# Two of eighteen sampling columns interpolated densely in every sub-block, and the turned row hats copied by ScalarE

## The chip, the cores and the metric

One core of a Trainium2 chip runs the whole network. The number that is compared is the device time of one execution in microseconds (us); of the kernel before there are two executions, 8801.63 and 8805.16, with the median 8803.4. TensorE is called PE here, VectorE DVE, ScalarE ACT, GpSimd POOL and SyncE SP.

## The reference

The input is `x`, 8 images of 56 x 56 pixels with 128 channels, all float32. Layer 0 is a deformable convolution block, layer 1 an additive attention over all 3136 tokens of an image with a routed expert layer behind it. Cut to what matters here:

```python
xp = x @ w_in + b_in
h = gelu(bn(depthwise_conv3x3(x) + dw_b))
offset = h @ w_off + b_off                    # 4 groups x 9 taps x 2
mask = softmax(h @ w_msk + b_msk, axis=taps)
def corner(yf, xf, wgt):                      # bilinear sampling of the padded 58 x 58 image
    valid = (yf >= 0) & (yf < H) & (xf >= 0) & (xf < W)
    v = img[clip(yf) * W + clip(xf)]
    return v * (wgt * valid)[..., None]
samp = corner(y0, x0, ...) + corner(y0, x0 + 1, ...) + corner(y0 + 1, x0, ...) + corner(y0 + 1, x0 + 1, ...)
y = einsum('nghwpc,nhwgp->nhwgc', samp, mask) @ w_out + b_out
x = x + gamma1 * layer_norm(y, ...)
x = x + gamma2 * layer_norm(gelu(x @ w_fc1 + b_fc1) @ w_fc2 + b_fc2, ...)
# layer 1
t = tanh(f[:, :, None, :] + g[:, None, :, :] + b1)      # every pair of tokens, 16 features
e = exp(einsum('bija,a->bij', t, w2) + b2) * strictly_lower_triangle
t = tokens + (e / e.sum(-1)) @ layer_norm(tokens)
out = t + routed_experts(layer_norm(t))                  # 64 experts, 8 tokens each
```

## The kernel before

**Work per image.** An image is cut into 7 bands of 8 rows, 49 sub-blocks of 64 pixels (7 to a band) and 25 attention blocks of 128 tokens. The 128 partitions hold, for a sub-block, its 64 pixels twice: each half has two of the four channel groups. So a sub-block has 2 x 9 = 18 sampling columns (`SAMPLES`). One column of 128 samples is fetched by one indirect DMA that POOL issues (L1380): it takes a 2 x 2 patch of 32 channels for each partition out of a table of patches in device memory. DVE multiplies the fetched columns by the four corner weights (step "weigh", L1620, three columns to an instruction) and sums them (step "sample", L1629). The fetched columns lie in four slots, `gather_slot(t)`; POOL may fill the slot of sub-block t when DVE has summed the sub-block that used it last, four sub-blocks earlier (three near the end of the image), by the semaphore `sampled`.

**Dense columns.** The last column or the last two of a sub-block are not fetched. `TWO_SLOTS = 1, 3` says in which slots it is two: the sub-blocks in slots 1 and 3, 13 + 10 = 23 of 49, fetch 16 columns (`gathered_columns`), the other 26 fetch 17. That is 810 fetches to an image and 23 x 2 + 26 = 72 dense columns (`NEARS`, `NNEAR`), which go in 36 pairs (`NHAT`). A dense column is interpolated from the whole image: DVE makes the hat function of the row distance, times a selector of one of four 14-wide spans of the image's columns (step "rows", L1578 to L1592, both columns of a pair in one go; it writes `hat`); PE turns it into `side_ps` (step "hat", L2052, four transposes); DVE copies it to `hatT` (step "hat", L1593 to L1598); for each of the two columns PE multiplies it with the map of the image (step "near", L2060, into `side_ps`), and DVE multiplies by the column hat and sums over 15 places (step "near", L1599 to L1609) into the last column of the slot. `hat`, `hatT`, `off_row` and `off_col` are single buffers, so a pair is one chain: rows, hat, copy, near, near.

**One bank for many.** `side_ps` is one bank of PSUM. The steps image_in, project_in, patches, conv, offsets, hat, near, route and logits of PE all write it, each only after the last one was read; PE waits for this in `side_free` (L1985). After "conv" the reader is ACT, in all other steps it is DVE, whose reads count up the semaphore `side_read`.

**Other work of the engines.** ACT takes tanh of every token pair (step "unit", 128 x w in one instruction, L1938), exp of the scores (L1948), and the Gelu of conv and MLP (L1913, L1923). PE also sums the scores (L2128) and makes the weighted values (L2157). DVE also has the layer norms (L1431 to L1468) and the copies of turned weights (L1697).

**Order.** Every engine runs a fixed list of steps; a step waits on semaphores where it needs another engine. The list is written out by a planner at build time: `needs()` has the dependencies, `due_times()` with the table `SHIFT` a priority for each kind of step, `LASTS` the assumed duration of each, and `simulate` picks on each idle engine the ready step that is due first. The result of `list_schedule` is one repeating period with steps of three neighbouring images, run as the body of a loop (`walk`). The first image has an order of its own (`first_order`), and so has the last with the expert layer of all images mixed in (`last_order`, `LATE_SHIFT`). In the last image all 18 columns are fetched from the sub-block `full` on (`columns`, L1122), and no dense step is run for them.

```python
TWO_SLOTS = 1, 3
SIDE_READER = {"conv": "act"}
```

## Time and profile before

| | |
|---|---|
| median of two executions | 8803.4 us |
| the profiled execution's own time | 8798.16 us |
| its span, first to last instruction | 8796.3 us |
| PE busy | 6909.1 us (79%) |
| DVE busy | 6651.2 us (76%) |
| ACT busy | 6757.9 us (77%) |
| POOL busy | 6354.8 us (72%), 6546 indirect DMAs |
| mean granted clock of PE | 0.918 |

"Busy" is the time in which an instruction of the engine runs. The idle time before an instruction is put down to what ended it: another engine (a name and a line; "DVEq L1399" is the drain behind a DVE step), a DMA, or "issue", where the profile shows nothing that was waited for. Idle times of 0.15 us or less are not put down to anything, but they are in the idle sum of a group. Windows are given in us from the start of the span.

### The profile page before, as it was taken

Reading aid. Unit: us, or ns where it says so; the run is one execution under the profiler, and the core shown is the slowest. Engines: PE = TensorE matmul, PEld = TensorE weight load, DVE = VectorE, ACT = ScalarE, POOL = GpSimd, SP = SyncE. Lnnn points to the kernel's source line nnn. Section 1 sums busy time; section 2 is a strip of 40 time slices with the busy share of each in tenths; the row PEclk is TensorE's granted clock in tenths of the full one; section 3 lists DMA queues with packets and bytes.
Section 4 is the critical chain, followed back from the end, with each engine's and each line's share of the span. In section 5 each row is a group of like instructions: output and inputs, shape, how many; then the busy total and the mean of one; then the engine's idle time right before and its main releaser. Section 6 shows DMA issues by size and latency. Waiting matters only on the chain.

```text
span 8796.3 us, 163541 instructions
## 1 busy us (share of the span) xinstructions
PE 6909.1 (79%) x50045; PEld 3461.2 (39%) x50045; DVE 6651.2 (76%) x18037; ACT 6757.9 (77%) x8222; POOL 6354.8 (72%) x6550
## 2 busy tenths in 40 slices
PE   5678878788777888778887788878887787767787
PEld 2333433434333333334334343343433333434444
DVE  6778877888778877788777887788877887776553
ACT  1358977788877888788977888768887788878992
POOL 4777777777777777777777777777777777777740
PEclk8789989899999999999998999989999999988997
DMA  3222222222222222222222222222222223335545
GB/s 90 61 79 74 61 61 61 81 70 61 63 68 78 65 63 61 72 80 60 63 60 79 75 62 61 61 83 67 62 63 69 78 64 70 106 101 168 143 125 183
DMA packets 554156, 693.05 MB, mean 79 GB/s; under 512 B 254400, under 2 KB 368960, under 8 KB 551136
## 3 DMA queue, kind: packets, MB, share of 16 engines
q0 software_dynamic: 209472, 429.42, 18.7%
q1 hardware_dynamic: 343808, 252.97, 10.2%
q8 instruction: 426, 6.98, 0.3%
q14 instruction: 450, 3.69, 0.1%
HBM read 568.99 MB, written 112.84 MB: 78 GB/s over the span
## 4 chain that ended last, share of the span: by engine, by line
POOL 38%; DVE 20%; issue 18%; PE 8%; ACT 7%; DVEq 7%; DMA 2%; SPq 0%; POOLq 0%; ACTq 0%
POOL pool_mem L1380 38%; DVEq L1399 6%; ACT tanh L1938 6%; DVE pool_mem L1620 3%; PE side_ps L2068 2%; PE score_ps L2128 2%; DVE y L1629 2%; DVE pool_mem L1607 1%; DVE hat L1602 1%; DVE bst L1446 1%; DVE expoT L1697 1%; DVE near_one L1438 1%; DVE pool_mem L1501 1%; PE side_ps L2038 1%; DVE hat L1589 1%
## 5 line engine op out<-in xcount | busy, mean ns | idle before, releaser
L1938 ACT ACTIVATE tanh<-key_rep,query 128x896 f32<-128x896 f32 (+7 forms) x6400 | 5539.3, 951 | 1131.2 <-DVEq L1399 582.0
L1380 POOL DMA_INDIRECT pool_mem<-patches_odd,pool_mem x3306 | 3214.0, 972 | 1034.3 <-issue 1002.6
L1380 POOL DMA_INDIRECT pool_mem<-patches_even,pool_mem x3240 | 3140.6, 969 | 1092.2 <-issue 978.2
L2128 PE MATMUL score_ps<-tanh,score_w 128*32 128x512 f32 (+3 forms) x24320 | 2680.0, 549 | 383.5 <-ACT tanh L1938 378.4
L2128 PEld LDWEIGHTS score_ps<-tanh,score_w 128*32 128x32 f32 x24320 | 692.4, 113 | 1803.0 <-issue 1140.4
L1620 DVE TENSOR_TENSOR pool_mem<-pool_mem 128x384 f32<-128x384 f32 (+2 forms) x2352 | 1070.2, 524 | 217.1 <-DMA pool_mem<-patches_even,pool_mem 107.5
L2068 PE MATMUL side_ps<-near_map,hatT 112*64 112x480 f32 x4080 | 1051.3, 638 | 202.0 <-DVEq L1399 180.8
L1629 DVE TENSOR_REDUCE y<-pool_mem 128x64 f32<-128x2304 f32 x392 | 999.0, 2548 | 30.8 <-issue 9.9
L2157 PE MATMUL value_ps<-values,expoT 128*128 128x129 f32 (+1 forms) x5200 | 784.9, 292 | 59.4 <-DVE expoT L1697 54.0
L2157 PEld LDWEIGHTS value_ps<-values,expoT 128*128 128x128 f32 (+1 forms) x5200 | 685.4, 199 | 174.3 <-DVE expoT L1697 105.4
L1697 DVE COPY expoT<-turn_ps 128x512 f32<-128x512 f32 (+4 forms) x800 | 456.1, 571 | 172.7 <-issue 100.7
L2007 PE MATMUL turn_ps<-ident,expo 128*128 128x128 f32 (+1 forms) x2632 | 465.0, 292 | 112.9 <-DVE expoT L1697 49.8
L2068 PEld LDWEIGHTS side_ps<-near_map,hatT 112*64 112x64 f32 x4080 | 294.7, 148 | 654.0 <-issue 636.0
L1948 ACT ACTIVATE expo<-score_ps,tiny 128x896 f32<-128x896 f32 (+9 forms) x416 | 382.9, 920 | 156.8 <-PE score_ps L2128 151.2
L1602 DVE TENSOR_TENSOR hat<-side_ps,off_col 128x480 f32<-128x480 f32 x510 | 333.2, 653 | 164.2 <-PE side_ps L2068 137.7
L2007 PEld LDWEIGHTS turn_ps<-ident,expo 128*128 128x128 f32 (+1 forms) x2632 | 313.4, 149 | 314.9 <-issue 149.8
L2038 PE MATMUL side_ps<-pool_mem,early 128*128 128x448 f32 x1008 | 408.2, 560 | 32.9 <-DVEq L1399 32.8
L1607 DVE TENSOR_REDUCE pool_mem<-hat 128x32 f32<-128x480 f32 x510 | 333.8, 655 | 60.9 <-issue 1.4
L1948 ACT ACT_TABLE_LOAD x196 | 251.5, 1283 | 138.1 <-PE score_ps L2128 134.6
L1923 ACT ACTIVATE hid<-chain_ps,b_hid 128x128 f32<-128x128 f32 (+1 forms) x800 | 227.0, 366 | 111.2 <-PE chain_ps L2097 109.4
L2007 PE MATMUL side_ps<-ident,hat 128*112 128x128 f32 x1020 | 191.9, 304 | 151.1 <-DVEq L1399 142.6
L2104 PE MATMUL chain_ps<-w_fc,hid 128*128 128x128 f32 (+1 forms) x1600 | 236.9, 293 | 80.1 <-ACT hid L1923 79.5
(192 smaller groups left out, 7394.9 us busy)
## 6 DMA issues: line engine op xcount, KB each, us to landing
pool_mem<-in_weight SPq DMA_DIRECT2D x64, 1024.0 KB, 9.1
pool_mem<-patches_odd,pool_mem POOLq DMA_INDIRECT x3306
pool_mem<-patches_even,pool_mem POOLq DMA_INDIRECT x3240
patches_even<-pool_mem SPq DMA_DIRECT2D x104, 256.0 KB, 2.0
patches_odd<-pool_mem SPq DMA_DIRECT2D x104, 256.0 KB
pool_mem<-in_x SPq DMA_DIRECT2D x56, 224.0 KB
x_tok<-in_x SPq DMA_DIRECT2D x192, 64.0 KB
x_d<-x SPq DMA_DIRECT2D x192, 64.0 KB
```

The source lines that it names most:

```text
L1380: pool.indirect_dma_start(gathered[:, b, j * 4 * CG:(j + 1) * 4 * CG], None, patches_flat[int(odd)], bass.IndirectOffsetOnAxis(ap=index[:, ...
L1399: return v.drain()
L1620: v.tensor_tensor(part, part, weight[:, lo:hi].unsqueeze(2) .to_broadcast([P, hi - lo, CG, 4]), ALU.mult)
L1629: v.tensor_reduce(y[:, i // 2 % 2, b].rearrange("p (g c) -> p g c", c=CG), product.rearrange("p (g t) c k -> p g c t k", g=2), AX_XY, ALU. ...
L1697: last = v.tensor_copy(expoT[:rows_, pi % 2, z[0]:z[1], :r], turn_ps[:rows_, z[0]:z[1], :r])
L1938: nc.scalar.activation(tanh[:, TANH_AT[ui][0]:TANH_AT[ui][1]], key_rep[:, lo:lo + w], ACT.Tanh, bias=query[:, col:col + 1]).then_inc(tanh_ ...
L1948: nc.scalar.activation(expo[:r, ci % 2, :w], score_ps[:r, ci % 2, :w], ACT.Exp, bias=tiny[:r, 2:3])\
L2007: return mm(out, src, ident[:r, :r], is_transpose=True, start=True, stop=True)
L2038: last = mm(side_ps[:, :BAND], taps[:, t], x_pad[:, i * BAND_ROWS + dy:(i + 1) * BAND_ROWS + dy, dx:dx + W], start=t == 0, stop=t == TAPS - 1)
L2068: last = mm(side_ps[h * SUB:(h + 1) * SUB, :CG * WINDOW], hatT[:HALF_ROWS, b, part, h * SUB:(h + 1) * SUB], near_map[:HALF_ROWS, h, part], ...
L2128: last = mm(score_ps[32 * col:32 * col + 32, ci % 2, lo:hi], score_w[:, place], tanh[:, TANH_AT[ui][0] + lo:TANH_AT[ui][0] + hi], start=pl ...
L2157: last = mm(value_ps[:r, :C + 1], expoT[:wj, pi % 2, z, :r], values[:wj, value_place(odd, j)], start=j == 0, stop=j == k)
```

## The change

All four slots are in `TWO_SLOTS`: every sub-block fetches 16 columns and has two dense ones. The step "hat" after PE's transposes moves from DVE to ACT: ACT waits for the transposes and for the last "near" of PE that read `hatT`, and copies 112 x 512 elements out of `side_ps`. PE waits on `hat_copied` before it writes `side_ps` again, as it does for "conv". `off_row` and `off_col` become two parts of one tensor `off`, and the step "rows" does its second and third operation on both parts at once, so that it has five instructions and not seven. The planner gets new numbers in `SHIFT`, a copy on ACT that needs no switch of tables, an earlier release of the bank for "near" and "offsets" (`SIDE_READ`), and for the last image the true count of columns to a sub-block (`whole`) in place of a mean.

```diff
@@ -188,7 +188,7 @@
-TWO_SLOTS = 1, 3
+TWO_SLOTS = 0, 1, 2, 3
...
@@ -252,11 +252,11 @@
 TENSOR_HANDOFF = 0.1
 STRETCH = {'pe': 1.0669, 'act': 1.0220, 'dve': 1.0077}
 SHIFT = {
-    "offsets": -1.517, "finish": -0.573, "x_in": -0.522, "mlp_out": 0.71, "score": 2.637, "rows": 0.223,
...
-    "mask": 1.236, "mix": -0.07,
...
@@ -275,15 +275,16 @@
 SIDE = ("image_in", "project_in", "patches", "conv", "offsets", "route", "logits", "hat", "near") + LATE_SIDE
-SIDE_READER = {"conv": "act"}
+SIDE_READER = {"conv": "act", "hat": "act"}
 FIRST = ("image_in", "project_in", "patches")
+SIDE_READ = {"near": .8, "offsets": .85}
...
     ("dve", "image_in"): .7, ("dve", "project_in"): .7, ("dve", "patches"): .8, ("dve", "offsets"): 4.7, ("dve", "weights"): 4.0,
-    ("dve", "rows"): 2.0, ("pe", "hat"): .9, ("dve", "hat"): .8, ("pe", "near"): 1.3, ("dve", "near"): 1.4,
+    ("dve", "rows"): 1.75, ("pe", "hat"): .9, ("act", "hat"): .75, ("pe", "near"): 1.3, ("dve", "near"): 1.4,
...
@@ -410,10 +411,10 @@
         out["dve", ("rows", p)] = [at(0, "dve", "weights", pair_of(p)[-1][0] // BAND_SUBS),
                                    before("dve", "near", 2 * p, NNEAR)]
         out["pe", ("hat", p)] = [at(0, "dve", "rows", p)]
-        out["dve", ("hat", p)] = [at(0, "pe", "hat", p)]
+        out["act", ("hat", p)] = [at(0, "pe", "hat", p), before("pe", "near", 2 * p, NNEAR)]
     for i, (t, a) in enumerate(NEARS):
         last = last_user(t)
-        out["pe", ("near", i)] = [at(0, "dve", "hat", i // 2), at(0, "sp", "map_in")]
+        out["pe", ("near", i)] = [at(0, "act", "hat", i // 2), at(0, "sp", "map_in")]
         out["dve", ("near", i)] = [at(0, "pe", "near", i), at(int(last < 0), "dve", "sample", last % NSUB)]
     for t in range(NSUB):
@@ -516,6 +517,9 @@
         nonlocal serial
+        if step[0] in SIDE_READ and engine == "dve" and at + SIDE_READ[step[0]] > 0:
+            events.append((at + SIDE_READ[step[0]], serial, "side", engine, n, step))
+            serial += 1
...
@@ -556,7 +560,9 @@
             times[n, e, step] = now
             busy[e] = True
             end = now + lasts(e, step) * stretch.get(e, 1)
-            if e == "act" and step[0] != "unit" and table != (step[0] in ("conv", "hidden", "e_gelu", "l_gelu")):
+            if e == "pool" and whole is not None and n == whole[0] and step[1] >= whole[1]:
+                end = now + SAMPLES * GATHER_US
+            if e == "act" and step[0] not in ("unit", "hat") and table != (step[0] in ("conv", "hidden", "e_gelu", "l_gelu")):
                 table = not table
                 end += TABLE_US
             begin(n, e, step, now, end)
@@ -565,6 +571,9 @@
         now, _, what, e, n, step = event
+        if what == "side":
+            side_free = True
+            continue
...
@@ -573,7 +582,7 @@
                 banks[bank_of[n, step]] = True
-        elif step[0] in SIDE and e == SIDE_READER.get(step[0], "dve"):
+        elif step[0] in SIDE and step[0] not in SIDE_READ and e == SIDE_READER.get(step[0], "dve"):
...
@@ -780,7 +789,7 @@
     todo += [(images - 1, e, s) for e, s in late]
-    return in_order(simulate(need, due_of, todo, [x for x in at if x[3] < 0], stretch={"pool": SAMPLES / (NEAR_AT + .5)}))
+    return in_order(simulate(need, due_of, todo, [x for x in at if x[3] < 0], whole=(images - 1, full)))
...
@@ -890,8 +899,8 @@
         beyond = sb("beyond", [P, BAND_SUBS * NEAR, SPANS + 1])
-        off_row = sb("off_row", [P, 2, H])
-        off_col = sb("off_col", [P, 2, WINDOW])
+        off = sb("off", [P, 2, H + WINDOW])
+        off_row, off_col = off[:, :, :H], off[:, :, H:]
...
@@ -1106,9 +1115,10 @@
         schedule = list_schedule()
 
-        side_uses_of = {age: sum(a == age and step[0] in SIDE and step[0] != "conv"
+        side_uses_of = {age: sum(a == age and step[0] in SIDE and step[0] not in SIDE_READER
                                  for a, step in order_of("pe", schedule)) for age in (-1, 0, 1)}
-        last_conv_of_period = [(age, step[1]) for age, step in order_of("pe", schedule) if step[0] == "conv"][-1]
+        last_of_period = {kind: [(age, step[1]) for age, step in order_of("pe", schedule) if step[0] == kind][-1]
+                          for kind in SIDE_READER}
 
@@ -1580,22 +1590,14 @@
                     v.tensor_tensor(off_col[:, :m], near_x[:, subs].unsqueeze(2).to_broadcast([P, m, WINDOW]),
                                     window_at[:, None, :].to_broadcast([P, m, WINDOW]), ALU.subtract)
                     settle()
-                    v.scalar_tensor_tensor(off_row[:, :m], off_row[:, :m], -1.0, off_row[:, :m], ALU.mult, ALU.min)
-                    v.scalar_tensor_tensor(off_col[:, :m], off_col[:, :m], -1.0, off_col[:, :m], ALU.mult, ALU.min)
-                    settle()
-                    v.tensor_scalar(off_row[:, :m], off_row[:, :m], -1.0, 1.0, ALU.max, ALU.add)
-                    v.tensor_scalar(off_col[:, :m], off_col[:, :m], -1.0, 1.0, ALU.max, ALU.add)
+                    v.scalar_tensor_tensor(off[:, :m], off[:, :m], -1.0, off[:, :m], ALU.mult, ALU.min)
+                    settle()
+                    v.tensor_scalar(off[:, :m], off[:, :m], -1.0, 1.0, ALU.max, ALU.add)
                     settle()
                     v.tensor_tensor(hat[:, :m * SPANS * H].rearrange("p (z b r) -> p z b r", b=SPANS, r=H),
                                     off_row[:, :m].unsqueeze(2).to_broadcast([P, m, SPANS, H]),
                                     near_span[:, subs].unsqueeze(3).to_broadcast([P, m, SPANS, H]), ALU.mult)
                     settle().then_inc(rows_ready.sem, 1)
-                elif what == "hat":
-                    m = len(pair_of(i))
-                    wait(hat_turned, n, i)
-                    v.tensor_copy(hatT[:HALF_ROWS, :m].rearrange("p z b r -> p (z b r)"), side_ps[:HALF_ROWS, :2 * P * m])\
-                        .then_inc(hat_copied.sem, 1)
-                    settle().then_inc(side_read, 1)
                 elif what == "near":
                     wait(near_done, n, i)
                     part = hat[:].rearrange("p (c x) -> p c x", x=WINDOW)
@@ -1912,6 +1914,13 @@
                     wait(params_done, n, i - 1)
                     nc.scalar.activation(h_band[:], side_ps[:, :BAND], ACT.Gelu, bias=bn[:, 1:2], scale=bn[:, 0:1])\
                         .then_inc(h_ready.sem, 1)
+                elif what == "hat":
+                    m = len(pair_of(i))
+                    wait(hat_turned, n, i)
+
+                    wait(near_done, n, 2 * i - 1)
+                    nc.scalar.copy(hatT[:HALF_ROWS, :m].rearrange("p z b r -> p (z b r)"), side_ps[:HALF_ROWS, :2 * P * m])\
+                        .then_inc(hat_copied.sem, 1)
                 elif what == "offsets":
                     wait(mask_shifted, n, i)
                     nc.scalar.activation(mask[:], mask[:], ACT.Exp).then_inc(mask_exp.sem, 1)
@@ -1977,15 +1986,17 @@
             earlier_uses = []
-            last_conv = []
+            last_by_act = {}
 
             def wait(ln, image, i):
                 pe.wait_ge(ln.sem, ln.after(image, i))
 
             def side_free():
 
-                if last_conv:
-                    wait(h_ready, *last_conv.pop())
+                if "conv" in last_by_act:
+                    wait(h_ready, *last_by_act.pop("conv"))
+                if "hat" in last_by_act:
+                    wait(hat_copied, *last_by_act.pop("hat"))
                 if side_uses or not (isinstance(earlier_uses[-1], int) and earlier_uses[-1] == 0):
                     pe.wait_ge(side_read, earlier_uses[-1] + len(side_uses))
@@ -2040,7 +2051,7 @@
                     side_uses.pop()
-                    last_conv.append((n, i))
+                    last_by_act["conv"] = n, i
...
@@ -2057,6 +2068,8 @@
                         last = turn(side_ps[:HALF_ROWS, z * P:(z + 1) * P], hat[:, z * HALF_ROWS:(z + 1) * HALF_ROWS],
                                     P, HALF_ROWS)
                     last.then_inc(hat_turned.sem, 1)
+                    side_uses.pop()
+                    last_by_act["hat"] = n, i
                 elif what == "near":
                     side_free()
                     wait(hat_copied, n, i // 2)
...
```

## Rows read from the trace of the kernel before

**Rows 1.** Groups of instructions by line, of POOL, whole run: busy us, mean ns, idle before.

```profile
L1380 POOL DMA_INDIRECT pool_mem<-patches_odd,pool_mem x3306 | 3214.0, 972 | 1034.3 <-issue 1002.6 <-DVE y L1629 31.7
L1380 POOL DMA_INDIRECT pool_mem<-patches_even,pool_mem x3240 | 3140.6, 969 | 1092.2 <-issue 978.2 <-DVEq L1399 71.6 <-DVE y L1629 42.4
```

**Rows 2.** Waits of POOL, whole run: us in total, times, longest us.

```profile
POOL pool_mem L1380 <- issue: 1980.8, 6500, 0.3
POOL pool_mem L1380 <- DVE y L1629: 74.1, 45, 13.7
```

**Rows 3.** Windows cut at each image's first fetch: length, then busy us by engine.

```profile
core 0: us, PE busy (x) PEld busy (x) DVE busy (x) ACT busy (x) POOL busy (x), PEclk, DMA share, GB/s
72.00:1118.40 1046.40, 767.47 (x4985) 373.18 (x4984) 808.41 (x2228) 628.23 (x803) 786.17 (x811) 0.85 0.26 67
1118.40:2154.80 1036.40, 817.44 (x5762) 400.26 (x5764) 812.64 (x2205) 798.29 (x976) 788.08 (x810) 0.92 0.26 67
2154.80:3193.80 1039.00, 830.91 (x6050) 405.10 (x6051) 826.66 (x2267) 843.42 (x1027) 786.69 (x810) 0.95 0.26 68
3193.80:4236.80 1043.00, 831.93 (x6020) 407.20 (x6022) 823.59 (x2257) 839.97 (x1023) 786.68 (x810) 0.94 0.26 67
...
7358.40:8481.50 1123.10, 858.17 (x7018) 462.89 (x7019) 753.61 (x1961) 966.52 (x1152) 852.48 (x876) 0.90 0.43 120
8481.50:8796.30 314.80, 250.12 (x1925) 152.65 (x1925) 107.23 (x252) 151.37 (x170) 0.02 (x1) 0.83 0.55 177
```

**Rows 4.** Waits of DVE in the window 3193.8 to 4236.8.

```profile
DVE pool_mem L1620 <- DMA pool_mem<-patches_odd,pool_mem: 22.1, 8, 8.1
DVE hat L1602 <- PE side_ps L2068: 18.3, 13, 3.0
DVE expoT L1697 <- issue: 14.1, 55, 0.3
```

**Rows 5.** Groups of DVE by line and shape, window 3193.8 to 4236.8.

```profile
L1607 DVE TENSOR_REDUCE pool_mem<-hat 128x32 f32<-128x480 f32 x72 | 47.1, 655 | 8.8 <-issue 0.5
L1602 DVE TENSOR_TENSOR hat<-side_ps,off_col 128x480 f32<-128x480 f32 x72 | 47.0, 653 | 22.3 <-PE side_ps L2068 18.3 <-issue 1.7
L1596 DVE COPY hatT<-side_ps 112x512 f32<-112x512 f32 x36 | 24.8, 688 | 3.5 <-issue 1.6
...
L1620 DVE TENSOR_TENSOR pool_mem<-pool_mem 128x256 f32<-128x256 f32 x26 | 10.9, 418 | 0.0
...
L1620 DVE TENSOR_TENSOR pool_mem<-pool_mem 128x128 f32<-128x128 f32 x23 | 6.5, 285 | 0.0
```

**Rows 6.** DVE in order of time, one step "rows": start us, duration us.

```profile
3614.69 0.28 DVE L1578 TENSOR_TENSOR off_row<-near_y,ruler 128x112 f32<-128x112 f32 x1
...
3615.15 0.28 DVE L1583 SCALAR_TENSOR_TENSOR off_row<-off_row 128x112 f32<-128x112 f32 x1
3615.34 0.18 DVE L1584 SCALAR_TENSOR_TENSOR off_col<-off_col 128x30 f32<-128x30 f32 x1
3615.60 0.32 DVE L1586 TENSOR_SCALAR off_row<-off_row 128x112 f32<-128x112 f32 x1
3615.74 0.21 DVE L1587 TENSOR_SCALAR off_col<-off_col 128x30 f32<-128x30 f32 x1
3616.02 0.62 DVE L1589 TENSOR_TENSOR hat<-off_row,near_span 128x448 f32<-128x448 f32 x1
```

**Rows 7.** Groups of PE by line and shape, window 3193.8 to 4236.8.

```profile
L2068 PE MATMUL side_ps<-near_map,hatT 112*64 112x480 f32 x576 | 147.5, 634 | 24.3 <-DVEq L1399 21.5 <-DMA near_map<-map_d 2.7
...
L2007 PE MATMUL side_ps<-ident,hat 128*112 128x128 f32 x144 | 26.4, 297 | 19.5 <-DVEq L1399 18.5 <-ACT pool_mem L1913 0.9
```

**Rows 8.** Groups of ACT by line and shape, window 3193.8 to 4236.8.

```profile
L1938 ACT ACTIVATE tanh<-key_rep,query 128x896 f32<-128x896 f32 x223 | 211.4, 1032 | 14.8 <-PE score_ps L2128 9.1 <-DVEq L1399 5.6
...
L1948 ACT ACT_TABLE_LOAD x25 | 32.1, 1283 | 21.5 <-PE score_ps L2128 21.3
...
L1923 ACT ACTIVATE hid<-chain_ps,b_hid 128x128 f32<-128x128 f32 x96 | 27.4, 368 | 13.4 <-PE chain_ps L2097 13.2
...
L1913 ACT ACTIVATE pool_mem<-side_ps,early 128x448 f32<-128x448 f32 x7 | 5.1, 725 | 9.3 <-PE side_ps L2038 9.3
```

More of the change, by code:

```diff
@@ L254 @@
 SHIFT = {
-    "offsets": -1.517, "finish": -0.573, "x_in": -0.522, "mlp_out": 0.71, "score": 2.637, "rows": 0.223,
-    "exp": -0.038, "turn_mid": -0.322, "logits": 0.116, "turn_norm": -1.205, "weights": 1.763, "keys": -0.237,
-    "weigh": 0.788, "image_in": 0.775, "hidden": -1.934, "route": -0.364, "project_in": -2.424, "unit": 2.119,
-    "norm2": 2.678, "norm": 0.238, "hat": -0.262, "turn": 0.53, "values": -0.001, "patches": -0.369, "conv": 0.843,
-    "mask": 1.236, "mix": -0.07,
+    "conv": 0.057, "exp": -0.038, "finish": 1.516, "hat": 0.146, "hidden": -2.201, "image_in": 0.775, "keys": -0.58,
+    "logits": 0.116, "mask": 1.32, "mix": -0.07, "mlp_out": 0.641, "norm": 0.238, "norm2": 3.717, "offsets": -1.774,
+    "patches": 1.45, "project_in": -2.424, "route": -0.364, "rows": 0.223, "score": 1.034, "turn": -0.67,
+    "turn_mid": -0.322, "turn_norm": -1.205, "unit": 2.119, "values": -0.001, "weigh": 2.042, "weights": 1.638,
+    "x_in": -0.522,
 }
@@ L492, in needs, with simulate @@
     return out
-def simulate(need, due, todo, earlier=(), early=(), stretch={}, release=None):
+def simulate(need, due, todo, earlier=(), early=(), stretch={}, release=None, whole=None):
     waiting, users = {}, {}
@@ L1402, in _ @@
                        mid_copied, norm_ready, norm_copied, keys_copied, masked, exp_copied, x2_ready, ln2_ready,
-                       ln2_copied, logits_copied, rows_ready, hat_copied):
+                       ln2_copied, logits_copied, rows_ready):
                 v.sem_inc(ln.sem, ln.lead)
@@ L1900, in _ @@
         def _(act):
-            for ln in (h_ready, mask_exp, gelu_done, tanh_done, exp_done):
+            for ln in (hat_copied, h_ready, mask_exp, gelu_done, tanh_done, exp_done):
                 nc.scalar.sem_inc(ln.sem, ln.lead)
@@ L2177, in begin @@
                 side_uses.clear()
-                last_conv.clear()
+                last_by_act.clear()
                 if isinstance(n, int) and n == 0:
@@ L2183, in begin @@
                     earlier_uses.append(n * sum(side_uses_of.values()) + (side_uses_of[-1] - side_uses_of[1]))
-                    age, i = last_conv_of_period
-                    last_conv.append((n - 1 - age, i))
+                    for kind, (age, i) in last_of_period.items():
+                        last_by_act[kind] = n - 1 - age, i
             def expert_hidden(bank, first, s):
```

## Prediction

> **What bounds the kernel now.** I read in this order: the groups of POOL, the waits of POOL, the windows cut at each image's first fetch, then for one steady image the waits of DVE and the groups of DVE, PE and ACT.
>
> The groups of POOL show 3306 + 3240 = 6546 indirect DMAs [rows 1]; the waits show that between them POOL loses 1980.8 us to nothing but issue, and only 74.1 us to DVE ("sample" late, so a slot not free) [rows 2]. So one fetch costs (3214.0 + 3140.6 + 1980.8) / 6546 = 1.273 us, and from the first fetch at 72 to the last at 8481.5 POOL does nothing else. POOL's 72% of busy time is the least of the four engines, and yet it sets the pace: 810 x 1.273 = 1031.4 us of the (7358.4 - 2154.8) / 5 = 1040.7 us that images 2 to 6 take each [rows 3].
>
> The reader is to see that DVE is close behind. In the image from 3193.8 it is busy 823.6 of 1043.0 us [rows 3]. Of the 219.4 idle us, 22.1 are waits for fetched data, 34.6 waits for PE (eleven rows, the largest is shown) and 2.0 for ACT [rows 4]. The other 160.7 have no one to blame: drains between dependent instructions, and short gaps in front of a step whose semaphore is long up, like the 55 of 0.25 us before the copies of L1697. They come with the instructions. So DVE needs 823.6 + 160.7 = 984 us an image. PE is busy 832 and ACT 840 [rows 3].
>
> **The change part by part, per image.**
>
> POOL: 49 x 16 = 784 fetches and not 810, 26 fewer: -33.1 us, to 998 us. In the first seven images 182 fetches go, 231.8 us. In the last image nothing goes but a fetch or two ahead of `full` (876 of 882 are made now [rows 3]): -2 us.
>
> DVE, dense columns: 98 and not 72, 26 more "near" steps. One is 0.653 + 0.655 us, with (22.3 - 18.3 + 8.8) / 72 = 0.178 of idle time that is no wait [rows 5]: 1.486 us, +38.6.
>
> DVE, rows: 49 pairs and not 36. One step runs from 3614.69 to 3616.64, with its last drain 2.03 us [rows 6]. Between 3615.15 and 3616.02 lie four instructions, 0.87 us; two with 142 elements take their place. The 30-wide and the 112-wide one differ by 0.10 us (0.18 and 0.28) over 82 elements, so 142 is 0.31, and the second, with a scalar, about 0.27; with a drain of 0.07 each 0.72. The step is then 1.88 us: 49 x 1.88 - 36 x 2.03 = +19.0.
>
> DVE, hat: 36 copies go, (24.8 + 3.5) / 36 = 0.786 us each [rows 5]: -28.3.
>
> DVE, weigh: the sixth instruction of 26 sub-blocks shrinks from 256 to 128 elements, 0.418 to 0.285 us [rows 5]: -3.5.
>
> DVE in sum: +25.8 us, 984 to 1010 us. **That is 12 us more than POOL's 998.** The copies move away and the steps get shorter, but 26 more dense columns cost more than both give back.
>
> ACT: 49 copies of 112 x 512 out of PSUM. No row has a copy on ACT. The nearest are its activations out of PSUM: 128 x 448 in 0.725 us, 128 x 128 in 0.368 [rows 8], so 0.0011 us an element and 0.80 us for 512. From below, the DVE copy's 0.688 [rows 5]; from above a copy with a table load ahead of it and one behind it, 0.80 + 2 x 1.283 = 3.4 us [rows 8]. I take 0.80: the tanh rows carry no load of their own though exp stands between them, so loads come between some functions only, and a copy is the plainest. +39 us, 840 to 879, and 130 us still free. The Trainium skill (ScalarE: Activation LUTs, Table sets) has the copy in every set, so that it never needs a load; no row here shows that.
>
> PE: 26 more "near", 147.5 / 72 = 2.05 us each, and 13 more "hat", 26.4 / 36 = 0.73 [rows 7]: +62.8 us, 832 to 895. PE's idle time was 211 us an image and would be about 135.
>
> Waits: what is late next is DVE. With DVE behind, POOL's data has landed when DVE comes, so of the 22 us for data I keep 2 (bounds 0 and 22). Of the 36.6 us for PE and ACT I keep 18: DVE arrives later than its partners, but 18.3 of them are DVE waiting for "near", a pair of steps that follow closely, and there are 36% more of these. The bounds are 0 and 36.6 + 18.3 x 26 / 72 = 43. POOL now waits for slots some 30 us an image, which costs nothing. The added wait of ACT for `near_done` is on a step that PE did before the transposes, so it costs nothing; but behind a copy that is late for its transposes stand the tanh steps of ACT, and behind a late copy stand PE's next use of `side_ps` and its scores.
>
> Sum: images 2 to 6 take 1010 + 20 = 1030 us and not 1040.7, five times -10.7 = -53. In images 0 and 1 DVE is busy 15 and 11 us less [rows 3], so it needs about 995 and 999; image 1 with 20 of waits is 1019 for 1036.4, -17. Image 0 has more waits at its start; I take 1028 for 1046.4, -18. The last image and the 314.8 us behind it stay but for the -2. That is -90 on the profiled execution's 8798.2 us: 8708. The median shown is 5 us above that execution: **8713 us**, a gain of 1.0%.
>
> **The rivals.**
>
> (A) The forecast, DVE takes over as the bound; with waits between 10 and 30 us an image, 8640 to 8790. Chance 0.55.
>
> (B) POOL keeps the pace. The new order, with the bank's release planned at the point where it happens, lets DVE's waits vanish, and gaps that I count as DVE's need give way. Then all fetches saved are time saved: 8803 - 232 - 2 = 8569. For it speaks that DVE's excess over POOL is only 12 us of 1010, hardly more than my error over a hundred kinds of instructions; against it that DVE would have to run without one wait, with PE at 895 and ACT at 879 of 998. 8560 to 8640, chance 0.17. The Trainium skill (Perfetto Trace Analysis, Identifying the Most-Contended Engine) calls occupancy a fair measure for VectorE: by it DVE goes from 79% to about 84% of an image, has room, and B would hold. The trace disagrees: 161 of the 219 idle us have no releaser.
>
> (C) The turned hats come late. The copy stands in ACT's fixed list among tanh steps of 1.03 us [rows 8], where DVE was at hand before; a copy late by part of a tanh holds PE's two "near", and DVE waits for them. Each 0.1 us that a pair costs DVE beyond the forecast is 49 x 7 x 0.1 = 34 us. From 0.26 us the kernel is no faster, from 0.8 us it is slower by 2%. At half a tanh, 0.5 us: 8885. For it: DVE's largest wait for PE is already this one [rows 4], and ACT itself waits on others for 200 us an image and so drifts against the plan. Against: DVE as the bound is the one that is late. 8803 to 9060, chance 0.24.
>
> (D) The copy needs tables: 49 x 3.4 = 165 us more on ACT, 1005 us an image before its own waits, of which half would keep it above 1090: 9100 and more. Chance 0.04.
>
> **How the numbers follow.** The time is A's. 8600 to 8880 leaves out the lower half of B (0.08) and the upper half of C with D (0.12). What a measurement can tell from no change is about 2%, 176 us: faster means below 8627, which is nearly all of B and a corner of A, 0.17; slower means above 8979, a fifth of C, and D, 0.08; the rest is 0.75.
>
> **What would show it.** POOL's fetches are 6362 or so, and its waits for DVE rise from 74 to some 200 us: A. If they stay under 100 us, B. In a steady image DVE is busy about 840 us, with waits of 20: A; waits for "near" above 40 us with ACT's copies in front of them: C. The copies last 0.8 us with no more table loads than now, else D. DVE's "rows" without two instructions should be 1.88 us long. I would be wrong outright if the last image or what lies behind it moved by more than 20 us, which I take as unchanged, or if DVE's need, busy plus unblamed idle time, came out far from 1010.

## The result, and the profile after

The changed kernel takes 8999.9 us (8997.57 to 9002.2, two executions) where the kernel before took 8803.4: 1.0227 times as long, 95% interval 1.0197 to 1.0256. That is longer clear of the noise, and outside the forecast range; whether it is slower by 2% is not settled, since the interval begins at 1.0197. The profiled execution has a span of 8995.5 us.

Windows of the changed kernel cut at each image's first fetch (columns as in [rows 3]):

```profile
72.50:1102.80 1030.30, 797.28 (x5170) 383.46 (x5168) 820.74 (x2205) 645.26 (x844) 762.20 (x785) 0.88 0.26 66
1102.80:2172.70 1069.90, 876.99 (x6143) 423.87 (x6147) 838.19 (x2244) 844.58 (x1045) 760.75 (x784) 0.93 0.24 64
2172.70:3247.90 1075.20, 890.57 (x6296) 428.95 (x6300) 847.51 (x2271) 865.30 (x1072) 766.49 (x784) 0.94 0.24 64
3247.90:4319.70 1071.80, 886.52 (x6296) 428.22 (x6300) 846.41 (x2270) 865.90 (x1072) 759.91 (x784) 0.94 0.24 64
...
7545.40:8679.40 1134.00, 872.18 (x7040) 465.48 (x7040) 762.20 (x1974) 962.61 (x1149) 847.13 (x874) 0.90 0.43 120
8679.40:8995.50 316.10, 247.28 (x1873) 149.66 (x1873) 103.64 (x240) 142.87 (x162) 0.00 (x0) 0.79 0.55 175
```

Images 2 to 6 take (7545.4 - 2172.7) / 5 = 1074.5 us each, against 1040.7 [rows 3]: +169 us. Image 1 is 33.5 us longer, image 0 is 16.1 us shorter, the last image 10.9 us longer; the rest is about as before. The loss is in the repeating period.

Waits of POOL, whole run of the changed kernel:

```profile
POOL pool_mem L1390 <- issue: 1921.9, 6260, 13.0
POOL pool_mem L1390 <- DVE y L1631: 498.3, 101, 20.9
```

Against [rows 2] the fetches that were saved are gone (6362 are left), and POOL stands 424 us longer for want of a free slot. In image 3 of the changed kernel DVE is busy 846.4 of 1071.8 us. Its groups and waits there, window 3247.9 to 4319.7, are these (the answers to [rows 4, 5]):

```profile
L1609 DVE TENSOR_REDUCE pool_mem<-hat 128x32 f32<-128x480 f32 x98 | 64.2, 655 | 11.5
L1604 DVE TENSOR_TENSOR hat<-side_ps,off 128x480 f32<-128x480 f32 x98 | 64.1, 654 | 36.1 <-PE side_ps L2081 30.6 <-issue 2.8
...
L1622 DVE TENSOR_TENSOR pool_mem<-pool_mem 128x128 f32<-128x128 f32 x49 | 13.9, 284 | 0.0
```

```profile
DVE hat L1604 <- PE side_ps L2081: 30.6, 23, 8.2
DVE pool_mem L1622 <- DMA pool_mem<-patches_odd,pool_mem: 17.9, 6, 5.9
DVE expoT L1699 <- issue: 13.1, 50, 0.6
DVE expoT L1699 <- PE turn_ps L2018: 6.8, 5, 3.1
```

One step "rows" in order of time (start, duration), the answer to [rows 6]:

```profile
4037.76 0.28 DVE L1588 TENSOR_TENSOR off<-near_y,ruler 128x112 f32<-128x112 f32 x1
...
4038.21 0.34 DVE L1593 SCALAR_TENSOR_TENSOR off<-off 128x142 f32<-128x142 f32 x1
4038.63 0.23 DVE L1595 TENSOR_SCALAR off<-off 128x142 f32<-128x142 f32 x1
4038.94 0.63 DVE L1597 TENSOR_TENSOR hat<-off,near_span 128x448 f32<-128x448 f32 x1
```

ACT and PE by group in the same window, the answers to [rows 7, 8]:

```profile
L1957 ACT ACT_TABLE_LOAD x26 | 33.4, 1283 | 24.1 <-PE score_ps L2141 23.8
L1922 ACT COPY hatT<-side_ps 112x512 f32<-112x512 f32 x49 | 28.4, 581 | 38.0 <-PE side_ps L2018 37.8
L1932 ACT ACT_TABLE_LOAD x22 | 28.2, 1283 | 5.6 <-PE chain_ps L2110 5.3
...
L1915 ACT ACT_TABLE_LOAD x6 | 7.7, 1283 | 3.3 <-PE side_ps L2049 3.2
...
L1926 ACT ACT_TABLE_LOAD x2 | 2.6, 1283 | 0.0
```

```profile
L2081 PE MATMUL side_ps<-near_map,hatT 112*64 112x480 f32 x784 | 194.3, 618 | 28.6 <-DVEq L1409 17.3 <-DMA near_map<-map_d 8.3 <-ACT hatT L1922 1.4
...
L2018 PE MATMUL side_ps<-ident,hat 128*112 128x128 f32 x196 | 37.4, 305 | 26.9 <-DVEq L1409 25.8 <-ACT pool_mem L1915 0.8
```

The durations are those of the forecast: a "near" step of DVE 1.48 us, "rows" from 4037.76 to 4039.57 and a drain, 1.89 us, PE's "near" 1.98. ACT's copy is shorter than my 0.80, 0.581 us. What is new is in the waits. Over images 2 to 6 DVE waited for "near", for fetched data and for the turned scores (L1697, later L1699), before and after:

```profile
DVE hat L1602 <- PE side_ps L2068: 84.2, 56, 3.3
...
DVE pool_mem L1620 <- DMA pool_mem<-patches_even,pool_mem: 68.9, 22, 8.1
DVE pool_mem L1620 <- DMA pool_mem<-patches_odd,pool_mem: 43.4, 15, 8.2
...
DVE expoT L1697 <- PE turn_ps L2007: 8.2, 15, 0.9
```

```profile
DVE hat L1604 <- PE side_ps L2081: 170.1, 111, 9.9
...
DVE pool_mem L1622 <- DMA pool_mem<-patches_even,pool_mem: 48.4, 17, 6.0
DVE expoT L1699 <- PE turn_ps L2018: 35.4, 24, 3.2
DVE pool_mem L1622 <- DMA pool_mem<-patches_odd,pool_mem: 34.0, 12, 5.9
```

Half of the growth for "near" stands in one place of each image. PE reads the map of the image from the single buffer `near_map`. Eight DMAs refill it (L1219) when PE has done the last "near" of the image before, and the first "near" of the new image waits for them. PE's waits for that over images 2 to 6, before and after:

```profile
PE side_ps L2068 <- DMA near_map<-map_d: 10.1, 5, 2.7
```

```profile
PE side_ps L2081 <- DMA near_map<-map_d: 45.9, 5, 10.1
```

One such place in the changed kernel, in order of time:

```profile
6475.58 13.29 SPq L1219 DMA_DIRECT2D near_map<-map_d  x8
...
6492.86 3.47 PE L2081 MATMUL side_ps<-near_map,hatT 112*64 112x480 f32 x8 [10.06 <-DMA near_map<-map_d]
...
6496.37 0.66 DVE L1604 TENSOR_TENSOR hat<-side_ps,off 128x480 f32<-128x480 f32 x1 [9.90 <-PE side_ps L2081]
```

The refill took as long before (13.19 us in the kernel before, from 6306.54), but there DVE lost only 1.4 us in all five places; in the changed kernel it waits 45.0 us in them, 9 us an image.

With each kernel's image cut into DVE's need (busy, drains, and gaps that nothing is blamed for), its waits for PE and ACT, and its waits for data, images 2 to 6 are on average 983 + 35 + 23 = 1041 us before and 1006 + 52 + 17 = 1075 us after. The sum is bookkeeping and holds for any kernel; which part counts, the experiments had to tell.

### The profile page after: what moved, and what is told of

It is laid out like the page before. It is cut to its first block, busy times and chain, and to the rows that moved or that the text cites. A ratio compares the mean times of both kernels' runs of the same rounds, so it can differ in the third digit from the quotient of the medians.

```text
span 8995.5 us, 169045 instructions
## 1 busy us (share of the span) xinstructions
PE 7278.8 (81%) x51885; PEld 3591.6 (40%) x51885; DVE 6804.3 (76%) x18102; ACT 6928.0 (77%) x8557; POOL 6186.9 (69%) x6366
## 4 chain that ended last, share of the span: by engine, by line
DVE 32%; POOL 21%; issue 15%; PE 11%; DVEq 10%; ACT 7%; DMA 2%; SPq 1%; POOLq 0%; ACTq 0%
POOL pool_mem L1390 21%; DVEq L1409 9%; ACT tanh L1947 6%; DVE pool_mem L1622 5%; PE side_ps L2081 4%; DVE y L1631 3%; DVE pool_mem L1609 3%; PE score_ps L2141 3%; DVE hat L1604 2%; DVE hat L1597 2%; DVE bst L1456 1%; DVE expoT L1699 1%; DVE pool_mem L1511 1%; DVE near_one L1448 1%; DVE ln_a L1476 1%
## 5 line engine op out<-in xcount | busy, mean ns | idle before, releaser
L1390 POOL DMA_INDIRECT pool_mem<-patches_odd,pool_mem x3226 | 3130.6, 970 | 1221.6 <-issue 970.4
L1390 POOL DMA_INDIRECT pool_mem<-patches_even,pool_mem x3136 | 3056.1, 975 | 1270.7 <-issue 951.5
L2081 PE MATMUL side_ps<-near_map,hatT 112*64 112x480 f32 x5552 | 1401.5, 627 | 233.8 <-DVEq L1409 144.5
L1622 DVE TENSOR_TENSOR pool_mem<-pool_mem 128x384 f32<-128x384 f32 (+1 forms) x2352 | 1044.5, 513 | 160.2 <-DMA pool_mem<-patches_odd,pool_mem 79.2
L2081 PEld LDWEIGHTS side_ps<-near_map,hatT 112*64 112x64 f32 x5552 | 388.9, 145 | 862.0 <-issue 839.1
L1604 DVE TENSOR_TENSOR hat<-side_ps,off 128x480 f32<-128x480 f32 x694 | 453.8, 654 | 290.7 <-PE side_ps L2081 254.8
L1699 DVE COPY expoT<-turn_ps 128x512 f32<-128x512 f32 (+4 forms) x800 | 455.6, 570 | 202.6 <-PE turn_ps L2018 101.6
L1609 DVE TENSOR_REDUCE pool_mem<-hat 128x32 f32<-128x480 f32 x694 | 454.4, 655 | 83.6 <-issue 2.8
L1922 ACT COPY hatT<-side_ps 112x512 f32<-112x512 f32 x347 | 201.6, 581 | 346.9 <-PE side_ps L2018 345.2
L2018 PE MATMUL side_ps<-ident,hat 128*112 128x128 f32 x1388 | 265.8, 307 | 217.8 <-DVEq L1409 205.5
L2018 PEld LDWEIGHTS side_ps<-ident,hat 128*112 128x112 f32 x1388 | 186.1, 140 | 349.5 <-issue 333.3
```

Of the source, the lines that this page charges most:

```text
L1390: pool.indirect_dma_start(gathered[:, b, j * 4 * CG:(j + 1) * 4 * CG], None, patches_flat[int(odd)], bass.IndirectOffsetOnAxis(ap=index[:, ...
L1604: v.tensor_tensor(part, side_ps[:, :CG * WINDOW].rearrange("p (c x) -> p c x", x=WINDOW), off_col[:, i % 2:i % 2 + 1, :].to_broadcast([P, ...
L1609: v.tensor_reduce(gathered[:, gather_slot(t), column].rearrange("p (c k) -> p c k", k=4)[:, :, 0], part, AX_X, ALU.add)
L1622: v.tensor_tensor(part, part, weight[:, lo:hi].unsqueeze(2) .to_broadcast([P, hi - lo, CG, 4]), ALU.mult)
L2018: return mm(out, src, ident[:r, :r], is_transpose=True, start=True, stop=True)
L2081: last = mm(side_ps[h * SUB:(h + 1) * SUB, :CG * WINDOW], hatT[:HALF_ROWS, b, part, h * SUB:(h + 1) * SUB], near_map[:HALF_ROWS, h, part], ...
```

## The experiments

The ratios are against executions of the kernel before on the same chip, whose medians are 8799 to 8810 us. "An image" is the mean of images 2 to 6 in the profiled execution. "Planned" is the period that the kernel's own `list_schedule` returns when the program is built. I had not used it for the forecast; it is 1048 us for the kernel before and 1077 for the changed one.

### Relief and burden in the order of the changed kernel

**s1_copy_twice**

```diff
-nc.scalar.copy(hatT..., side_ps...).then_inc(hat_copied.sem, 1)
+nc.scalar.copy(hatT..., side_ps...)
+nc.scalar.drain()
+nc.scalar.copy(hatT..., side_ps...).then_inc(hat_copied.sem, 1)
```

> The changed kernel (9000 us) in its own order, with ScalarE's copy of the turned row hats made twice (a drain between), so that each of the 343 pairs of the first seven images gets it at least 0.58 us later. Theory 'late copy' (the hats arrive late from ScalarE and VectorE waits for that): most of it is paid, 343 x 0.6 = +200 us, 9150 to 9220. Theory 'VectorE first' (VectorE's own instructions and the waits that the order leaves it set the time): ScalarE has 200 us an image to spare, under +50 us, 9000 to 9050. Theory 'TensorE first': the same as 'VectorE first', as its near steps wait 1.4 us an image for that copy.

Measured 9049 us, ratio 1.0277 (1.0247 to 1.0307); 1079.0 an image, +4.5. Delaying every pair by 0.6 us costs 49 us in all and not 200, the upper end of what the theory 'VectorE first' had. PE's "near" waits for ACT's copy, images 2 to 6 of the changed kernel:

```profile
PE side_ps L2081 <- ACT hatT L1922: 7.6, 17, 1.2
```

That is 17 of 490 times. With the two other steps of PE that wait for this copy before they write `side_ps` it is 18.5 us in 35 times, 3.7 us an image. ACT is mostly there first: it waits for the transposes (37.8 us in the row of its copies above). A late copy does not explain the loss.

**s2_dve_near_half**

```diff
-part, side_ps..., off_col...to_broadcast([P, CG, WINDOW])
+part[:, :CG // 2], side_ps...[:, :CG // 2], off_col...to_broadcast([P, CG // 2, WINDOW])
-gathered[...][:, :, 0], part
+gathered[...][:, :CG // 2, 0], part[:, :CG // 2]
```

> The changed kernel in its own order, but VectorE interpolates only 16 of 32 channels in each dense step (the output lacks the rest): two instructions of 0.65 us become about 0.40 each, some 49 us an image less work on VectorE. Theory 'VectorE first': nearly all of it comes back until the fetches bind at 998 us an image, 7 x 45, about 8690. Theory 'TensorE first': little, 8950 or more. Theory 'late copy': little as well, 8950 or more.

Measured 8829 us, ratio 1.0032 (1.0018 to 1.0046); 1052.2 an image, -22.3. The two instructions take 0.405 us each, so DVE's need falls by 48 us an image, and about half of that comes back (the profiled execution is 18 us above the median). The result lies between the theories, 8690 and 8950 or more. DVE's waits grow by 26 us: for "near" from 34 to 39 us an image, for data from 17 to 26, and smaller ones.

**s3_pe_near_half**

```diff
-for part in range(2):
+for part in range(1):
...
-near_map[:HALF_ROWS, h, part], start=part == 0, stop=part == 1)
+near_map[:HALF_ROWS, h, part], start=True, stop=True)
```

> The changed kernel in its own order, but TensorE multiplies only two of the four spans in a dense step (the output lacks the rest): 0.9 us less of its time in each of 98 steps, 86 us an image. Theory 'TensorE first' (its near step takes 1.76 us of its queue where the planner thinks 1.39, and TensorE is what VectorE waits for): most of it comes back, down to the fetches' pace, about 8600. Theory 'VectorE first': VectorE keeps its need of 1005 us an image and loses only the waits for TensorE, at most 50 us an image, so 8650 to 8850. Theory 'late copy': 8900 or more.

Measured 8914 us, ratio 1.0123 (1.0094 to 1.0153); 1064.3 an image, -10.2. It is outside both bets on a single engine, and where 'late copy' had it, which s1 excludes. PE's busy time falls by 57 us an image, from 888 to 831, at a granted clock of 0.92 and not 0.94. DVE's waits for "near" over images 2 to 6 fall to 94.4 us in 49 times:

```profile
DVE hat L1604 <- PE side_ps L2081: 94.4, 49, 8.0
...
DVE pool_mem L1622 <- DMA pool_mem<-patches_even,pool_mem: 58.7, 19, 6.5
```

So a large relief of PE is worth no more than the waits that it shortens: DVE's for PE and ACT fall by 13 us an image.

**s4_one_fetch_less**

```diff
+def fetched(n, t):
+    return columns(n, t) - 1
-for j in range(columns(n, t)):
+for j in range(fetched(n, t)):
-v.memset(gathered[:, :, (SAMPLES - 1) * 4 * CG:], 0.0)
+v.memset(gathered[:, :, (NEAR_AT - 1) * 4 * CG:], 0.0)
```

> The changed kernel in its own order with 15 fetches to a sub-block and not 16 (the sixteenth column stays zero, VectorE still weighs it): 49 x 1.27 = 62 us an image less for GpSimd. Theory 'the fetches still count' (the slots come free late, then data comes late, VectorE's 17 us of waits for data and more go away): 8880 or less. Theories 'VectorE first' and 'TensorE first': GpSimd waits 77 us an image already, so only the last image's fetches count and VectorE's waits for data, 8900 to 8980.

Measured 8873 us, ratio 1.0077 (1.0048 to 1.0106); 1058.8 an image, -15.7 for 62 us of fetches taken away. That is what 'the fetches still count' had, and 'VectorE first' missed it. DVE's waits for data nearly vanish, from 17 to 2 us an image, and those for PE stay:

```profile
DVE hat L1606 <- PE side_ps L2083: 172.7, 115, 10.7
...
DVE pool_mem L1624 <- DMA pool_mem<-patches_even,pool_mem: 5.8, 3, 2.5
```

The relief is worth what DVE had waited for data, 17 us, and no more, although POOL was already standing 77 us an image. So it must wait in some places of the image and be late in others.

**s6_half_7_20** and **s7_half_30_43**

```diff
+cg = CG // 2 if 7 <= NEARS[i][0] < 21 else CG      # or 30 <= ... < 44
```

> The changed kernel in its own order; VectorE interpolates 16 of 32 channels only for the dense columns of sub-blocks 7 to 20 (the output lacks the rest): 28 steps an image, some 14 us less work on VectorE an image, 98 us in seven. Theory 'stretches' (an image has stretches in which the fetches set the pace and VectorE waits, sub-blocks 7 to 20, and others in which VectorE has no wait left and GpSimd stands, sub-blocks 30 to 45; four slots carry no slack from one to the other): nothing or little, 0 to -25 us. Theory 'spread evenly' (the waits are scattered by the order; half of VectorE's work counts wherever it lies): -49 us.

> The same for sub-blocks 30 to 43, also 28 steps an image. Theory 'stretches': most of the 98 us comes back, -65 to -98. Theory 'spread evenly': -49 us, as for sub-blocks 7 to 20.

Measured 8970 us, 1.0190 (1.0173 to 1.0207), and 8963 us, 1.0175 (1.0158 to 1.0192); 1070.2 and 1068.3 an image, -4.3 and -6.2 for some 14 us of work taken away. The whole gain is 30 and 37 us, for 49 by 'spread evenly'. The theory of the stretches falls: the loss lies in neither, and the difference between the two is inside the intervals. In both places work on DVE counts by a third to a half, with one profiled execution each.

**s8_fetch_and_pe** (the edits of s3 and s4 together)

> The changed kernel in its own order with both one fetch to a sub-block less (49 an image) and TensorE's dense step halved (two of four spans; the output lacks both). Theory 'VectorE plus its waits' (an image takes what VectorE's instructions need, 1004 us, plus what VectorE waits for data and for TensorE: 2 + 51 us with fewer fetches, 19 + 38 us with the shorter dense step): both reliefs add up, images 2 to 6 take 1004 + 2 + 38 = 1045 us, 8770 to 8800. Rival 'one common cause' (the same steps are late in both): no more than the better one of the two alone, 8870.

Measured 8764 us, ratio 0.9954 (0.9937 to 0.9970); 1045.2 an image, which is 1006 of need, 35 of waits for PE and ACT and 4 for data. The two reliefs add up: -10.2 and -15.7 alone, -29.3 together. One common cause is refuted; 1045 us an image is what the other theory had, and the whole time is 6 us below its range. Images 2 to 6 of this kernel, its window and DVE's waits:

```profile
2101.90:7328.00 5226.10, 4126.11 (x29504) 2019.00 (x29504) 4234.12 (x11351) 4326.01 (x5356) 3587.30 (x3676) 0.92 0.24 63
```

```profile
DVE hat L1606 <- PE side_ps L2083: 79.4, 53, 7.4
...
DVE pool_mem L1624 <- DMA pool_mem<-patches_even,pool_mem: 12.7, 6, 2.8
```

### The kernel before, relieved of fetches

**s5_before_fetch_less** (the edit of s4 in the kernel before)

> The kernel before in its own order with one fetch to a sub-block less (49 an image, 62 us of GpSimd; the column stays zero and is still weighed). The last image gives back its 62 us in any case. Theory 'the fetches bind everywhere' (my prediction's reading of the kernel before): each of the other seven gives back 41 to 62 us, 8310 to 8460. Theory 'stretches': only where VectorE has slack, at most half, 20 to 30 us an image, 8530 to 8600.

Measured 8651 us, ratio 0.9821 (0.9805 to 0.9837); 1022.4 an image. Of 62 us of fetches 18 come back, less than either theory had it. Images 2 to 6, the window and the waits of DVE:

```profile
2106.60:7218.90 5112.30, 4160.50 (x30139) 2044.52 (x30139) 4124.67 (x11293) 4203.59 (x5116) 3720.19 (x3806) 0.94 0.25 66
```

```profile
DVE hat L1604 <- PE side_ps L2070: 78.3, 59, 2.7
...
DVE pool_mem L1622 <- DMA pool_mem<-patches_even,pool_mem: 4.5, 2, 3.1
```

This is the central run. Even in the kernel before, where POOL hardly ever stood, an image could not get below about 1022 us: DVE's 983 and 37 of waits for PE and ACT. The other 44 us of fetches saved brought nothing: POOL stood 50 us an image. With the same relief the changed kernel takes 1058.8 (s4), 36 more: 21 of need and 16 of waits for PE and ACT.

### Parts of the change undone, or one done alone

In these runs the planner writes the lists anew, so each price is that of the part with the order that goes with it.

**u1_23_dense**

```diff
-TWO_SLOTS = 0, 1, 2, 3
+TWO_SLOTS = 1, 3
```

> The changed kernel with TWO_SLOTS = 1, 3 again: 23 sub-blocks with two dense columns, all else new (copy on ScalarE, five instructions, new priorities and planner). Theory 'work on VectorE': the dense columns are the whole loss; VectorE's need falls to about 950 us an image, the fetches bind again at 1031, about 8750 to 8800. Theory 'the order' (the period is that of the planned order, which no engine's need explains; the planner's own period was 1048 us for the kernel before and is 1077 for the changed one, measured 1041 and 1075): planned 1044, so 8750 to 8800 as well. Theory 'late copy': 26% fewer pairs, still slower than before, 8900.

Measured 8757 us, ratio 0.9948 (0.9925 to 0.9970); 1032.6 an image, where the fetches (1031) bind: POOL waits 2 us an image for a slot. The theories of work and of order had it alike, that of the late copy is refuted. The rest of the change is a small gain; the second dense column in the other 26 sub-blocks costs 9000 - 8757 = 243 us. DVE's need here is 941 us and its waits are 92, 79 of them for PE and ACT. From here to the changed kernel the need grows by 65, the waits fall by 23, and the image gets 42 us longer.

**u2_copy_on_dve** (step "hat" and its wait back from `block.scalar` to `block.vector`, `SIDE_READER = {"conv": "act"}`)

> The changed kernel with the copy of the turned hats on VectorE again (49 x 0.79 us = 39 us an image more on it), all else new. Theory 'late copy': about 8850, faster than 9000. Theory 'work on VectorE': need 1045 and waits of 40 or more, 9050 to 9150. Theory 'the order': planned period 1101 and not 1077, 9150 to 9200.

Measured 9227 us, ratio 1.0481 (1.0450 to 1.0511); 1104.5 an image. The copy on ACT is worth 227 us, more than any of the theories had. DVE's need is 1050, 44 us more than in the changed kernel, and 30 of it count; its waits are 14 us shorter.

**u3_old_shift** (`SHIFT` of the kernel before)

> The changed kernel with the table SHIFT of the kernel before: every engine has exactly the same instructions, only in another order. Theories 'work on VectorE' and 'late copy': need and copies are the same, within 30 us of 9000. Theory 'the order': planned period 1089 and not 1077, 12 x 7 = 80 us more, 9060 to 9110.

Measured 9042 us, ratio 1.0271 (1.0241 to 1.0301); 1081.0 an image, outside both theories and halfway between them: 6.5 us more where the plan had 12.

**u4_dense_only**

```diff
-TWO_SLOTS = 1, 3
+TWO_SLOTS = 0, 1, 2, 3
```

in the kernel before.

> The kernel before with TWO_SLOTS = 0, 1, 2, 3 and nothing else of the change. Theory 'work on VectorE': need 983 + 61 = 1044 us an image (26 dense steps, 13 row steps and 13 copies more, less the weigh steps' part) and waits of 60, so 1105 an image, 9200 to 9300. Theory 'the order': planned period 1146, 9450 to 9550. Theory 'late copy': VectorE copies itself, no more than 9000.

Measured 9519 us, ratio 1.0813 (1.0781 to 1.0844); 1148.0 an image, where the theory of the order had it. The need is 1057, the waits are 91, 49 of them for "near":

```profile
DVE hat L1602 <- PE side_ps L2068: 247.2, 142, 8.5
```

So the copy on ACT, the shorter "rows" and the new order repair 519 of the 716 us that the dense columns cost by themselves.

### Other orders

**o1_other_order** (a third `SHIFT`)

> The changed kernel with a third table SHIFT, from a search of an hour over the planner: the same instructions in another order, planned at 1062 us an image and not 1077. Theory 'the order': 7 x 15 = 105 us less than 9000, so 8870 to 8920, still above the kernel before. Theory 'work on VectorE': the same work, within 30 us of 9000.

Measured 8945 us, ratio 1.0154 (1.0137 to 1.0171); 1064.7 an image. That is between the theories, 9.8 us less an image where the plan had 15. Need is 1003, waits for PE and ACT 45. Three orders of the same instructions give 1064.7, 1074.5 and 1081.0 us an image: the order moves 16 us, but none gets near DVE's need.

**o2_23_dve_copy** (`TWO_SLOTS = 1, 3`, copy on DVE, all else new, searched `SHIFT`)

> 23 sub-blocks with two dense columns and the copy on VectorE, as in the kernel before, with the five-instruction rows, the planner's new parts and a table SHIFT from a search of an hour: planned at 1034 us an image, where its own fetches bind. Theory 'the order': 1031 to 1035 an image, 8740 to 8770, as fast as the version with the copy on ScalarE (8757) though VectorE has 28 us more to do. Theory 'work on VectorE': need 975 and at least 55 of waits, 1031 to 1041, 8750 to 8810.

Measured 8748 us, ratio 0.9937 (0.9920 to 0.9953), just inside the range of 'the order' and just below that of 'work on VectorE'; 1035.2 an image in a profiled execution that is 22 us above the median.

**o5_23_act_copy** (u1_23_dense with a searched `SHIFT`)

> 23 sub-blocks with two dense columns and the copy on ScalarE, SHIFT from a search of 40 minutes, planned at 1034 and not 1044 us. The version without the search took 1032.6 us an image, where the fetches (1031) already bind: no room left, 8740 to 8760 by both theories; below 8730 would say that something else than the fetches bound it.

Measured 8738 us, ratio 0.9926 (0.9910 to 0.9943), the fastest of the versions that compute the whole output, 0.7% below the kernel before and 2 us below the range of both theories. POOL does not wait once in images 2 to 6:

```profile
POOL pool_mem L1384 <- issue: 1234.3, 4050, 0.3
```

**o3_30_dense**

```diff
-    return gather_slot(t) in TWO_SLOTS
+    return t in range(0, 30)
...
+if a == 0 and not is_two(last_user(t) % NSUB):
+    v.memset(gathered[:, gather_slot(t), column], 0.0)
+    settle()
```

> Two dense columns in the first 30 sub-blocks of an image (one memset more where a slot changes from one to two), copy on ScalarE, SHIFT from a search of an hour: 803 fetches, 1022 us, planned at 1039. VectorE's need is about 941 + 7 x 1.6 + 6 = 958 us. Theory 'the order': 1033 to 1040 an image, 8750 to 8800. Theory 'work on VectorE': 958 + 60 of waits is below the fetches' 1022, so 1025 an image, 8690 to 8720, faster than both kernels.

Measured 8792 us, ratio 0.9992 (0.9982 to 1.0001); 1041.3 an image. It is 54 us slower than o5, though the need of 962 is far below the fetches' 1022: 'work on VectorE' is refuted, 'the order' had it. Seven fetches fewer are lost again before DVE is full. Whether that is due to the seven further sub-blocks or to the dense ones standing side by side in the first 30 was not separated.

Over all versions planned and measured periods agree within 12 us, and the plan had +29 for the change where +34 was measured: 1048 and 1040.7 (before), 1077 and 1074.5 (changed), 1044 and 1032.6 (u1), 1101 and 1104.5 (u2), 1089 and 1081.0 (u3), 1146 and 1148.0 (u4), 1062 and 1064.7 (o1), 1034 and 1035.2 (o2), 1034 and 1032.9 (o5), 1039 and 1041.3 (o3).

## Why the prediction was wrong, point by point

- **Fetches saved: right.** 6362 were forecast and made. A steady image's fetches are 998 us of POOL.
- **Durations and DVE's need: right.** 1010 us forecast, 1006 measured. DVE did take over from POOL, which then stood 77 us an image (30 forecast).
- **PE +62.8, ACT +39.** PE is busy 888 us for 895 forecast, ACT 866 for 879.
- **The step that failed is the term for the waits**: "of the 22 us for data I keep 2" and "of the 36.6 us for PE and ACT I keep 18". Measured are 17 and 52 us an image. That is 49 us too few in the waits, less 4 in the need: 45 us an image, 223 in images 2 to 6. Image 1 adds 51, also in the waits; the last image adds 13, inside the 20 that the prediction allowed. My upper bound for PE, 43 us, was too low as well: "near" waits doubled, from 84.2 us in 56 times to 170.1 in 111, for 36% more steps. Of the 85.9 us of growth 43.6 stand behind the refill of `near_map`, which the forecast does not mention.
- **Why the reason behind it failed.** I argued that an engine that becomes the bound arrives late and so no longer waits. That holds only in part: from u1 to the changed kernel 65 us more need took 23 of 92 us of waits away, and in s2 48 us less need brought 26 us of waits back. The forecast let 59 us of waits shrink to 20. What is left does not depend on the fetches: with them out of the way the waits are 39 us in the kernel before (s5) and 55 in the changed one (s4). That they are kept up because DVE and PE hand work to and fro is argued and not shown; PE's own waits for DVE are 147 us an image before and 132 after. The data waits did not go either: s4 shows that 62 us of fetches fewer remove them although POOL already stood 77 us.
- **The reading of the bound was too simple before any arithmetic.** POOL's 1031 of 1041 us looked like the one pace. s5 shows a second limit 18 us below the measured 1041, DVE's need and its waits, 1022 us. The change saved 33 us of fetches, of which at most 18 could count, and raised the second limit by 36 (s4 against s5), 21 of it need and 16 waits.
- **Rival B** asked for DVE without a wait: refuted. The Trainium skill (Perfetto Trace Analysis, Identifying the Most-Contended Engine) calls occupancy a fair measure of how close an engine is to its limit, which would leave DVE room at 79%; DVE's busy share of a steady image stayed at 79% while its relief by 48 us brought 22 (s2). By it ACT, busy 81%, would be nearer its limit than DVE, yet 27 us more work for ACT cost 4.5 us an image (s1). Here the measurement speaks against occupancy alone as the measure.
- **Rival C** ended on the right side, at about its 2% point, with the wrong mechanism: DVE's waits for "near" rose from 17 to 34 us an image, not above its mark of 40, PE's "near" waited for the copy 17 times in 490, and s1 priced a delay of 0.6 us at a quarter. Its sign to look for, ACT's copies in front of the waits, is not there.
- **Rival D** did not come: an image of the changed kernel has 56 table loads and one of the kernel before 58, and none stands at the line of the copy. The Trainium skill (ScalarE: Activation LUTs, Table sets) has a copy in every set; the trace agrees.

**Still open.** No run takes away the refill of `near_map`, by a second buffer or an order with other work in that gap, so what its 9 us an image are worth is not known; u3 has 7 of them and is slower. What sets off the other late "near" steps isn't singled out. Nor did a run give "hat" or "near" a bank of their own, so what sharing `side_ps` costs is open. That an order for 49 sub-blocks exists that keeps its waits under 20 us isn't excluded; the best of three had 61 with those for data. The 11 us of the last image were not followed up. Over half of s1's 49 us is before image 2 (20 us, 16.5 of it in image 0) and behind image 6 (8.5), and was not explained.

## What to carry to other kernels

When two engines are within some 5% of the same pace, take the bounding resource away in an experiment before you pay with another: one fetch less in the kernel before would have shown that 33 us were worth 18 at most. On lists in fixed order do not let an engine's waits vanish in the forecast when it becomes the bound: here 65 us more need took away only 23 of 92 us of waits. Look also for the one place of a period where a single buffer is refilled; work that hid it before may be gone after the change. Where a kernel brings a planner whose period agrees with the measured one, look at what it says of the change, since its queues hold the waits that sums of durations leave out.

## What the runs showed of the hardware

ACT's plain copy of 112 x 512 float32 out of PSUM took 0.581 us, less than DVE's 0.688 for the same data [rows 5] and less than the 0.80 that its activations out of PSUM with a bias suggested. Merging a 30-wide and a 112-wide DVE instruction into one of 142 took 0.310 us on average, where the two took 0.277 and 0.183 but overlapped: the second started 0.19 us after the first [rows 6]. In the two steps "rows" shown, the two merges together shortened the stretch from 0.87 to 0.73 us.
